# An embedding, interaction and MLP kernel on 8 cores: x kept by dimension for step 0, and the partial sums of a dimension laid out as pairs

### What does this kernel compute?

```python
e = jnp.stack([tbl_f[ids[:, f]] for f in range(32)], axis=1)      # (1024, 32 fields, 32 dims)
x0 = prev = e
outs = []
for W in (filter_0, filter_1):                                     # W[0]: (32*32, 128), (32*128, 128)
    z = jnp.einsum('bhd,bmd->bhmd', x0, prev)
    z = z.reshape(b, h * m, d)
    cur = jax.nn.relu(jnp.einsum('bpd,pn->bnd', z, W[0]))
    prev = cur
    outs.append(cur)
z = jnp.sum(jnp.concatenate(outs, axis=1), axis=-1)                # (1024, 256)
h = jnp.concatenate([z, dense_ctx], axis=1)
h = jnp.maximum(h @ W_top1 + b_top1, 0.0)                          # 512
h = jnp.maximum(h @ W_top2 + b_top2, 0.0)                          # 256
y = h @ W_top3                                                     # (1024, 1)
```

### What was edited?

- `rows` keeps no repeated fields. A second tile, `by_dim`, holds x for the first four dimensions with the field innermost, fields 0 to 31 and then 0 to 18 again; VectorE fills it by seven small copies, and step 0's products read it.
- The gathers of two large tables (the ninth and the twelfth) wait until the second and the third batch of one-hot lookups is filled.
- Step 1's y0 is taken by ScalarE and VectorE three banks earlier than before.
- `parts` holds its units as pairs side by side: the elements of two units alternate, so each unit is written, and by the multiply-adds read, at every second word. The reduce reads the pair innermost.
- The fifth ScalarE bank is no longer merged by GpSimd: ScalarE writes it straight into `parts`, and the reduce of such a dimension goes over 12 units in place of 8.

```diff
--- before.py
+++ after.py
@@ -54,6 +54,8 @@
 X_LOADS = 6
 
 LOOKUPS = DOUBLED - F
+WRAPPED = SHIFTS * (U0 - 1) - 1
+BY_DIM = F + WRAPPED + 1
 SPAN = 2 * P
 SPREAD = COLS // P
 SPREADS = -(-LOOKUPS // SPREAD)
@@ -64,6 +66,7 @@
 
 W1_LOADS = ((0, 2), (2, 3), (3, 4))
 LOW_PIECES = 2
+LOOKED_BEFORE = {8: 2, 11: 3}
 
 WARM_FIRST, WARM = 2, 1
 GATHER_ENDS = (F - 4, F - 3, F - 2, F - 1, F)
@@ -92,17 +95,13 @@
     return sum(len(banks_of(engine, *divmod(g, DC))) for g in range(DC * q + e))
 
 
-def folds_before(g):
-
-    return sum(len(banks_of("A", *divmod(i, DC))) > POOLED for i in range(g))
-
-
 POOLED = 4
 PAIR_UNITS, FOLD_UNITS = POOLED * HB // 2, POOLED * HB // 4
 
 
 FOLD_AT = HB
-PART_UNITS = FOLD_AT + FOLD_UNITS
+FIFTH_AT = FOLD_AT + FOLD_UNITS
+PART_UNITS = FIFTH_AT + HB
 
 
 Z_AT = (0, 1, 2)
@@ -111,6 +110,7 @@
 FIRST_Z_AT = ((0, 6), (1, 2), (1, 5))
 FIRST_MM_AT = (2, 5)
 Y0_AT, HIGH_Y0_AT = (3, 4), (3, 3)
+FIRST_Y0_AT, FIRST_HIGH_Y0_AT = (3, 1), (3, 0)
 FAR_ROUND_AT, FAR_LOW_AT, FIRST_FAR_LOW_AT = (1, 2), (2, 4), (1, 6)
 REDUCE_K = 7
 RECTIFY_AT = (1, 4)
@@ -156,7 +156,8 @@
         x_last = nc.dram_tensor("x_last", [1, F * P], F32)
 
         idx = sb("idx", [P, F], I32)
-        rows = sb("rows", [P, DOUBLED * D])
+        rows = sb("rows", [P, F * D])
+        by_dim = sb("by_dim", [P, DC, BY_DIM])
         xt = sb("xt", [P, 2, COLS])
         xs = [sb(f"xs{p}", [P, U0, COLS]) for p in range(2)]
         xp = [sb(f"xp{p}", [P, 1, COLS]) for p in range(2)]
@@ -170,12 +171,11 @@
         lane_values = sb("lane_values", [P, 2])
         less_high = sb("less_high", [P, 2])
         less_w = sb("less_w", [P, N])
-        folded_sum = sb("folded_sum", [P, HB, N])
         wh1 = sb("wh1", [P, F * N], F32R)
         wl1 = sb("wl1", [P, F * N], F32R)
         yh = [sb(f"yh{p}", [P, COLS], F32R) for p in range(2)]
         yl = [sb(f"yl{p}", [P, COLS], F32R) for p in range(2)]
-        parts = sb("parts", [P, DC, PART_UNITS, N])
+        parts = sb("parts", [P, DC, PART_UNITS // 2, N, 2])
         pools = sb("pools", [P, 2, (POOLED + 1) * HB, N])
         paired_sum = sb("paired_sum", [P, 2 * HB, N])
         y1 = sb("y1", [P, DC, N])
@@ -331,27 +329,38 @@
 
         MLP_LOADS = 5
 
+        def units_of_part(e, first, end):
+
+            return parts[:, e, first // 2:end // 2, :, :].rearrange("p k n t -> p k t n")
+
+        def unit_of_part(e, u):
+
+            return parts[:, e, u // 2, :, u % 2]
+
+        def part_units(q, e):
+
+            return PART_UNITS if len(banks_of("A", q, e)) > POOLED else FIFTH_AT
+
         def rows_of_slice(j):
 
             return slice(0, SHIFTS * HALF if j == U0 - 1 else P)
 
         def first_factors(e, first, last):
 
-            x = rows[:, 0:1]
+            x = by_dim[:, e, 0:1]
             part, n, h = list(x.ap[0]), last - first + 1, rows_of_slice(first).stop // SHIFTS
-            return (bass.AP(x.tensor, x.offset + e, [part, [0, n], [D, h], [0, SHIFTS]]),
-                    bass.AP(x.tensor, x.offset + e + SHIFTS * first * D, [part, [SHIFTS * D, n], [D, h], [D, SHIFTS]]))
+            return (bass.AP(x.tensor, x.offset, [part, [0, n], [1, h], [0, SHIFTS]]),
+                    bass.AP(x.tensor, x.offset + SHIFTS * first, [part, [SHIFTS, n], [1, h], [1, SHIFTS]]))
 
         def half_factors():
 
-            x = rows[:, 0:1]
+            x = by_dim[:, 1, 0:1]
             part = list(x.ap[0])
-            return (bass.AP(x.tensor, x.offset + 1, [part, [1, DC - 1], [D, HALF], [0, SHIFTS]]),
-                    bass.AP(x.tensor, x.offset + 1 + HALF * D, [part, [1, DC - 1], [D, HALF], [D, SHIFTS]]))
+            return (bass.AP(x.tensor, x.offset, [part, [BY_DIM, DC - 1], [1, HALF], [0, SHIFTS]]),
+                    bass.AP(x.tensor, x.offset + HALF, [part, [BY_DIM, DC - 1], [1, HALF], [1, SHIFTS]]))
 
         FULL_MADE = (2, 4, 5, 6)
         HALF_MADE = (3, 7)
-        by_act = batch[PICKS[-1][0]][0] * D
 
         def rest_copied_by(j):
 
@@ -457,18 +466,11 @@
                 pool.wait_ge(z_far_made, v - 1)
                 nc.gpsimd.tensor_tensor(z[:, U0 - 1, :], xs[p][:, U0 - 1, :], xp[p][:, 0, :], ALU.mult).then_inc(z_made, 1)
 
-            def is_five(q, e):
-
-                return len(banks_of("A", q, e)) > POOLED
-
             def pair(q, e):
 
                 g, n = DC * q + e, PAIR_UNITS
                 if g:
-                    if is_five(*divmod(g - 1, DC)):
-                        pool.wait_ge(folded, folds_before(g))
-                    else:
-                        pool.wait_ge(merged, g)
+                    pool.wait_ge(merged, g)
                 pool.wait_ge(act_taken, banks_before("A", q, e) + POOLED)
                 nc.gpsimd.tensor_tensor(paired_sum[:, :, :], pools[:, e % 2, 0:n, :], pools[:, e % 2, n:2 * n, :],
                                         ALU.add).then_inc(paired, 1)
@@ -477,25 +479,10 @@
 
                 g, n = DC * q + e, FOLD_UNITS
                 pool.wait_ge(paired, g + 1)
-                if is_five(q, e):
-                    if g:
-                        pool.wait_ge(merged, g)
-                    to, made = folded_sum[:, :, :], folded
-                else:
-                    if g >= DC:
-                        pool.wait_ge(reduced, g - DC + 1)
-                    to, made = parts[:, e, FOLD_AT:PART_UNITS, :], merged
-                nc.gpsimd.tensor_tensor(to, paired_sum[:, 0:n, :], paired_sum[:, n:, :], ALU.add).then_inc(made, 1)
-
-            def merge(q, e):
-
-                g = DC * q + e
-                pool.wait_ge(folded, folds_before(g) + 1)
-                pool.wait_ge(act_taken, banks_before("A", q, e) + POOLED + 1)
                 if g >= DC:
                     pool.wait_ge(reduced, g - DC + 1)
-                nc.gpsimd.tensor_tensor(parts[:, e, FOLD_AT:PART_UNITS, :], folded_sum[:, :, :],
-                                        pools[:, e % 2, POOLED * HB:, :], ALU.add).then_inc(merged, 1)
+                first, second = (paired_sum[:, i:i + n, :].rearrange("p (k t) n -> p k t n", t=2) for i in (0, n))
+                nc.gpsimd.tensor_tensor(units_of_part(e, FOLD_AT, FIFTH_AT), first, second, ALU.add).then_inc(merged, 1)
 
             def far_product():
 
@@ -530,6 +517,8 @@
             nc.gpsimd.iota(span_of[:, :], [[1, span_of.shape[1]]], base=0, channel_multiplier=0).then_inc(iota_made, 1)
             pool.wait_ge(idx_loaded, NDMA)
             for f in range(LOOKUPS, F):
+                if f - LOOKUPS in LOOKED_BEFORE:
+                    pool.wait_ge(look_filled, LOOKED_BEFORE[f - LOOKUPS])
                 gather(f)
             pool.wait_ge(w0_loaded, NDMA)
             nc.gpsimd.tensor_tensor(w0, w0, w0_both[:, 1, :, :], ALU.add).then_inc(w0_summed, 1)
@@ -559,8 +548,6 @@
                         far_product()
                     pair(q, e)
                     fold(q, e)
-                    if is_five(q, e):
-                        merge(q, e)
 
             pool.wait_ge(acc0_made, QS)
             sum_over(acc0[:, :], sum0, 1, sum0_made)
@@ -571,13 +558,16 @@
 
                 g, own = DC * q + e, banks_of("A", q, e)
                 if a == 0 and g >= 2:
-                    act.wait_ge(merged, g - 1)
+                    act.wait_ge(paired, g - 1)
+                if a == POOLED and g >= DC:
+                    act.wait_ge(reduced, g - DC + 1)
                 number = banks_before("A", q, e) + a
                 act.wait_ge(act_filled, number + 1)
                 for i in range(HB):
                     h = HB * own[a] + i
                     x = h * D + DC * q + e
-                    ins = nc.scalar.activation(pools[:, e % 2, HB * a + i, :], ps_a[number % A_RING][:, i * N:(i + 1) * N], ACT.Copy,
+                    to = unit_of_part(e, FIFTH_AT + i) if a == POOLED else pools[:, e % 2, HB * a + i, :]
+                    ins = nc.scalar.activation(to, ps_a[number % A_RING][:, i * N:(i + 1) * N], ACT.Copy,
                                                scale=rows[:, x:x + 1])
                 ins.then_inc(act_taken, 1)
 
@@ -672,9 +662,6 @@
             high_filter_1(0)
             high_filter_1(1)
             far_filter_high()
-            act.wait_ge(rows_picked, len(PICKS) - 1)
-            nc.scalar.activation(rows[:, F * D:F * D + by_act], rows[:, 0:by_act], ACT.Copy).then_inc(doubled_by_act, 1)
-
 
             copy_ahead(0, 1)
             copy_ahead(U0 - 1, U0 - 1)
@@ -700,7 +687,7 @@
                         if q < QS - 1:
                             if (e, k) == FAR_ROUND_AT:
                                 far_high(q + 1)
-                            if (e, k) == HIGH_Y0_AT:
+                            if (e, k) == (HIGH_Y0_AT if q else FIRST_HIGH_Y0_AT):
                                 high_y0(q + 1)
 
 
@@ -731,8 +718,9 @@
                 bank, h, d = ps_d[number % D_RING], HB * banks_of("D", q, e)[a], DC * q + e
                 if a == 0:
```

(40 more changed lines are left out.)

### What does the profiler show before the change?

The page is one execution under the profiler, slowest core; times in us unless marked ns, Lnnn a source line. Parts: engine busy times, 40 slices in busy tenths (PEclk is TensorE's granted clock), DMA queues, the critical chain, the costliest instruction groups (busy, mean ns, idle before and its releaser), DMA issues.

```text
span 253.3 us, 3738 instructions; the slowest of 8 cores (248.7 to 253.3 us)
## 1 busy us (share of the span) xinstructions
PE 239.4 (94%) x1064; PEld 185.7 (73%) x1064; DVE 215.9 (85%) x455; ACT 180.6 (71%) x619; POOL 213.7 (84%) x138
## 2 busy tenths in 40 slices
PE   7746989999899999999999999999999999999895
PEld 3736665867688678868886788678867886788794
DVE  7425694999999999997999799979997999799962
ACT  3603275984699669976997699769975997699512
POOL 6786293897479979999999999999999999999930
PEclk9995999999999999999999999999999999999999
DMA  6995029957000188009900800090000000000000
GB/s 134 284 319 212 1 88 282 263 179 237 0 1 0 35 218 311 21 3 237 309 35 2 247 3 0 0 247 3 4 0 0 0 5 0 0 0 1 3 0 0
DMA packets 9062, 23.33 MB, mean 92 GB/s; under 512 B 1473, under 2 KB 1730, under 8 KB 8658
## 3 DMA queue, kind: packets, MB, share of 16 engines
q1 hardware_dynamic: 8624, 22.89, 30.5%
q0 software_dynamic: 416, 0.21, 0.5%
q10 hardware_dynamic: 2, 0.00, 0.0%
HBM read 22.29 MB, written 0.80 MB: 91 GB/s over the span
## 4 chain that ended last, share of the span: by engine, by line
PE 76%; DVE 15%; issue 6%; ACT 2%; POOL 0%; POOLq 0%; DVEq 0%; ACTq 0%
PE ps_a L1070 29%; PE ps_d L1070 22%; PE ps L1012 8%; DVE parts L744 5%; DVE y L756 4%; PE ps L1159 3%; PE ps_a L1105 2%; PE ps_d L1105 2%; PE ps_a L1076 1%; PE ps L1037 1%; DVE parts L734 1%; PE ps L1076 1%; DVE xs L762 1%; ACT pools L589 1%; DVE z L800 1%
## 5 line engine op out<-in xcount | busy, mean ns | idle before, releaser
L580 ACT ACTIVATE pools<-ps_a,rows 128x128 f32<-128x128 f32 x564 | 154.5, 398 | 18.9 <-PE ps_a L1070 17.6
L744 DVE SCALAR_TENSOR_TENSOR parts<-ps_d,rows,parts 128x128 f32<-128x128 f32 x304 | 82.6, 342 | 11.8 <-PE ps_d L1070 9.6
L473 POOL TENSOR_TENSOR paired_sum<-pools 128x1024 f32<-128x1024 f32 x31 | 74.8, 2412 | 12.5 <-ACT pools L580 12.0
L756 DVE TENSOR_REDUCE y<-parts 128x128 f32<-128x1024 f32 x31 | 62.0, 1999 | 0.0
L1070 PE MATMUL ps_a<-wh,yh 128*128 128x512 f32 x141 | 54.9, 390 | 0.0
L1070 PE MATMUL ps_a<-wl,yh 128*128 128x512 f32 x141 | 52.5, 391 | 1.2 <-DVE yl L817 0.8
L1070 PE MATMUL ps_a<-wh,yl 128*128 128x512 f32 x141 | 52.5, 391 | 0.0
L1070 PE MATMUL ps_d<-wh,yl 128*128 128x512 f32 x107 | 42.0, 392 | 0.0
L1070 PE MATMUL ps_d<-wl,yh 128*128 128x512 f32 x107 | 41.8, 390 | 0.0
L1070 PE MATMUL ps_d<-wh,yh 128*128 128x512 f32 x107 | 41.7, 390 | 0.0
L1070 PEld LDWEIGHTS ps_a<-wl,yh 128*128 128x128 f32 x141 | 26.5, 188 | 7.4 <-DVE yl L817 1.3
(11 more groups left out here) (123 smaller groups left out, 241.3 us busy)
## 6 DMA issues: line engine op xcount, KB each, us to landing
xs<-x_dram SPq DMA_DIRECT2D x35, 256.0 KB, 5.0
w_plain<-in_filter SPq DMA_DIRECT2D x1, 2048.0 KB, 13.3
looked<-x_last SPq DMA_DIRECT2D x1, 2048.0 KB, 14.4
xp<-x_dram SPq DMA_DIRECT2D x7, 256.0 KB, 3.3
parts<-in_filter SPq DMA_DIRECT2D x1, 1024.0 KB
parts<-in_filter SPq DMA_DIRECT2D x2, 512.0 KB
w<-in_w_top SPq DMA_DIRECT2D x2, 512.0 KB, 6.3
looked<-in_small_tables SPq DMA_DIRECT2D x1, 960.0 KB
```

Of the source, the lines that this page charges most:

```text
L473: nc.gpsimd.tensor_tensor(paired_sum[:, :, :], pools[:, e % 2, 0:n, :], pools[:, e % 2, n:2 * n, :], ALU.add).then_inc(paired, 1)
L580: ins = nc.scalar.activation(pools[:, e % 2, HB * a + i, :], ps_a[number % A_RING][:, i * N:(i + 1) * N], ACT.Copy, scale=rows[:, x:x + 1])
L744: ins = nc.vector.scalar_tensor_tensor(out=parts[:, e, i, :], in0=bank[:, i * N:(i + 1) * N], scalar=rows[:, x:x + 1], in1=parts[:, e, i, ...
L756: nc.vector.tensor_reduce(y1[:, e, :], parts[:, e, 0:PART_UNITS, :].rearrange("p u n -> p n u"), AX.X, ALU.add).then_inc(reduced, 1)
```

### How long did it take before?

| | us |
|---|---|
| median of 3 runs | 256.28 (255.63 to 256.7) |
| profiled execution | 255.22 |
| its span (slowest core; cores 248.7 to 253.3) | 253.3 |
| TensorE matmuls busy | 239.4 |
| VectorE busy | 215.9 |
| GpSimd busy | 213.7 |
| ScalarE busy | 180.6 |
| VectorE: 304 multiply-adds into `parts` (L744) | 82.6 |
| VectorE: 31 reduces of `parts` (L756) | 62.0 |
| GpSimd: 17 merges of a fifth bank (L497) | 22.9 |

### What happened to the run time?

The kernel now needs 1.6% less time.

The changed kernel takes 252.25 us (median of 4 runs, 251.63 to 252.59) against 256.49 us of the kernel before in the same comparison (255.63 to 256.7): a ratio of 0.984, 95% interval 0.982 to 0.986. Its profiled execution took 252.59 us, with a span of 250.7 us on the slowest core (cores 247.5 to 250.7).

A forecast was written before the change was run, and what follows sets the result against it. TensorE was taken to bound steps 1 to 6, and the chain over VectorE the start, step 0 and the last step. Sum: 256.3 - 1.4 - 1.2 - 0.9 - 0.8 = 252.0 us, range 249.0 to 259.0.

The forecast's parts named there:

- shorter reduces: On VectorE's chain, pairs shorten three reduces of step 0 (1.4 us) and four in the last step (1.2 us left by TensorE).
- x kept by dimension: In the start, the two 512-element products fall from 2.91 to perhaps 1.5 us, less 0.5 for copies: 0.9 us gained.
- y0 taken three banks earlier: At step 1's start, taking y0 ahead removes about 0.8 us of waiting.
- the waits between the gathers: GpSimd's waits between the gathers were put at zero gain.
- Steps 1 to 6: TensorE bounds these steps, 25.46 us apart; removing or shortening GpSimd's merges and VectorE's reduces there gives nothing.
- The rival: Multiply-adds on every second word slow down in all steps: 18 us more, 273 us in all; slower given 0.18.

### Why was the prediction right in the total and wrong in its parts?

The time was forecast at 252.0 us and measured at 252.25. The forecast added up gains of 2.6 us for shorter reduces, 0.9 us for x kept by dimension, 0.8 us for y0 taken three banks earlier, and nothing for the waits between the gathers. The three terms together were 2.1 us too large (0.6, 0.9 and 0.6), and the waits, put at nothing, gave 2.0 to 2.6 us. That the total came out within 0.3 us is luck.

**The measured gain has two main causes of about equal size: two waits between GpSimd's gathers, and partial sums laid out as pairs.** With nothing but the waits added, the kernel before went from 254.1 to 251.5 us on the slowest of cores 0 to 3, 2.6 us. The other way round, the changed kernel without the waits took 251.3 us, 2.0 us more than a kernel timed beside it that had the waits and all the rest of the change but y0 ahead, and 1.0 us more than the changed kernel itself in another comparison. With the pairs undone and the fifth bank merged on GpSimd again, the time from step 1's y0 to the last of step 7's y0 was 1.2 us longer and from there to the last dimension's matmuls 0.8 us, 2.0 us together; with the merge put back but the pairs kept, neither changed.

**The waits in the gathers were put at zero, without a reason.** This is the step that failed most. The idle pieces between the lookups' matmuls stood in the slowest core's chain of waits, and the forecast did not ask what would become of them. On cores 0 to 3 the last lookup matmul of the kernel before starts at 25.1 to 26.9 us, on cores 4 to 7 at 17.8 to 18.8 us. With the waits all eight are done by about 19 us. Not all of these 7 us come back. The windows of TensorE (us, busy (matmuls), granted clock, DMA share, GB/s) show it, for core 3 before:

```profile
10.00:20.00 10.00, 5.24 (x34) 0.94 0.99 317
20.00:25.00 5.00, 3.79 (x14) 0.50 0.51 193
25.00:30.00 5.00, 5.00 (x21) 0.93 0.00 0
```

and for the slowest core after, core 2:

```profile
10.00:20.00 10.00, 9.20 (x62) 1.00 0.99 308
20.00:25.00 5.00, 1.78 (x4) 0.99 0.78 235
25.00:30.00 5.00, 4.10 (x13) 0.50 0.00 0
```

The DMA engines are full from 10 to 20 us in both. After the change TensorE does its lookups there, then has little to do until the last gather lands, and at 25 us it drops to the lower clock: the first transposes take 421 ns (273 before), and the stretch up to step 1's y0 takes 27.0 us on this core against 24.4 on core 1, which kept its clock through this stretch. The chain of the slowest core after says what sets the start now:

```profile
18.70 0.94 POOL rows L443
19.65 0.30 issue
19.95 5.89 DMA rows<-in_tbl,idx
25.84 0.04 issue
25.89 2.08 PE ps L1073 x2
27.96 0.07 issue
28.04 1.30 PE ps_a L984 x5
```

The last gather, issued at 18.70 us, lands at 25.84. So the lookups, 7 us earlier, moved the first transposes by 2.6 us (29.3 to 26.7 us, means over cores 0 to 3, with the waits alone).

**The pairs: 2.6 us forecast, 2.0 measured.** The mechanism was right and so were the durations: 1.2 and 1.7 us forecast for a reduce of 8 and 12 units, 1206 and 1742 ns measured. The two sizes were 1.4 us in step 0 (measured 1.2, all of it after step 1's y0 has started) and 1.2 us in the last step (measured 0.8). What was off is the number of reduces on the path. The forecast counted three in step 0 and four in the last step; the chain of the slowest core before has two and three:

```profile
57.91 1.88 DVE y L756
...
62.66 1.93 DVE y L756
...
221.73 2.02 DVE y L756
...
227.54 1.94 DVE y L756
...
233.28 1.94 DVE y L756
```

In step 0 one reduce of 12 units (0.3 us less) and one of 8 (0.8 us less) make 1.1 us. In the last step the three make 1.4 us, of which TensorE, which then sets the chain, leaves 0.8. Steps 1 to 6 gained nothing, as forecast: their period is 25.46 us in both kernels.

**The rival did not come.** Multiply-adds that read and write every second word were feared to become slower, 273 us in all. They took 342 ns before and after; the 512-element products that begin each sum took 682 and 679 ns.

**x by dimension: 0.9 us forecast, nothing measured.** On cores 0 to 3 step 0's 512-element products took 1182 to 1645 ns, 1361 in the mean, where 1460 to 1468 was their time before; the forecast had let two of them shrink from 2.91 to 1.5 us. On the changed kernel's chain (core 2) the two took 3.19 us. And with the copies the first transposes came later: 27.4 against 26.6 us with and without them, both kernels with the waits; 30.3 against 29.3 us in the kernels after and before, both without the waits, though there the last lookup matmul came 0.5 us later too. At full clock 0.6 us of it comes back by step 1's y0 (24.5 us from the first transpose, against 25.1 before). Put back to products from the rows, the slowest of cores 0 to 3 took 249.5 us, against 249.8 with x by dimension.

**y0 ahead: 0.8 us forecast, 0.2 measured.** The wait before step 1's first bank was 0.8 us in the kernel before. With short reduces and y0 taken late it was 0.5 us, and taking y0 three banks earlier shortened the stretch up to the last y0 from 159.5 to 159.3 us.

**What stays open.** Why TensorE sat idle for up to 2.5 us at a time between single lookup matmuls on cores 0 to 3, with no wait shown, and why holding back five of thirteen gathers ends it, the profile does not tell. The tables' DMAs were expected to be what was late; the records put at most 0.7 us down to them. No load of instructions was recorded in those gaps. Nor is it known why cores 4 to 7 are spared.

### What carries over to other kernels?

When a change touches the start of a kernel on many cores, read the start of each core, not that of the slowest alone: here four of eight cores were 7 us late at one point, and removing that gave about half of the gain. Sums that are reduced later can be interleaved in pairs: the strided reduce of 1024 elements went from 1999 to 1206 ns, and the instructions that write every second word paid nothing. Taking work off an engine that sets no end (the merges here) gives nothing, and a relayout by small copies ahead of the first use costs time on the way to that use: here the copies took back what the products gained.

### What did the runs show of the hardware?

- A step of two 4-byte words in SBUF cost nothing to any engine that used it: VectorE's multiply-adds 342 and 342 ns, its products 682 and 679 ns, GpSimd's folds into `parts` 1353 and 1334 ns (means, plain and pairs), ScalarE's writes 398 ns plain and 386 ns into the pairs. (With the fifth bank merged on GpSimd again, its folds into the pairs took 1470 ns from 60 to 210 us and its merges into the same pairs 1300 ns, so the step alone is not what made them longer; no run shows what did.) Reading one 4-byte word in every 512 bytes, VectorE's reduce of 1024 elements took 1999 ns, against 1206 with two neighbouring words at a time. This agrees with the lines of 16 bytes that the Trainium skill gives ("SBUF — State Buffer", Specifications (TRN2)).
- TensorE's clock after a gap is not the same on all cores. In the changed kernel cores 1 and 2 were both busy for 1.7 to 1.8 of the 5 us from 20 to 25 us; core 1 kept the full clock from 25 to 30 us, core 2 was granted 0.50.
- GpSimd's gathers and TensorE's matmuls share no data until the rows are used, and still two waits between gathers took away 5 us of TensorE's idle time (5.8 and 0.7 us on core 3) for which the records show no cause.
- VectorE's copies that pick single words out of `rows` took very different times on cores 0 to 3 of the changed kernel: 203 to 1290 ns for 60 elements, 572 to 1006 ns for 76, 179 to 447 ns for 36. No experiment shows why.
